# LSTM weights kept in their own buffer, their later splits and the expert weights' splits traded in time, and another order of loads

## The chip, the cores and the metric

The kernel runs on all 8 cores of one Trainium2 chip. Each core takes 4 of the 32 batches and nothing is exchanged between cores. The metric is the device time of the slowest core in microseconds (us). A core has TensorE (PE; its weight loads are shown apart as PEld), VectorE (DVE), ScalarE (ACT), GpSimd (POOL) and SyncE (SP); every engine works through its own list of instructions in order, and they meet through semaphores. DMA queues bring data from the device memory into SBUF.

## The reference

```python
x = x + gnn(layernorm(x))          # x: 32 batches x 256 tokens x 128
x = x + ffn(layernorm(x))

def gnn(x):
    h = relu(einsum('ts,bsh->bth', adj, x @ Wg0 + bg0))
    h = relu(einsum('ts,bsh->bth', adj, h @ Wg1 + bg1))
    for p in range(1, 5):                       # windows of p tokens
        last = lstm_last(Wih[p-1], Whh[p-1], bih[p-1], bhh[p-1], windows(h, p))
        h[:, last token of each window] = last  # the next p reads this
    return h

def ffn(x):                                     # 32 experts, hidden width 32, top 1
    idx = argmax(x @ router_w.T + router_b)
    h = relu(x @ W1[idx] + b1[idx])
    return relu(h @ W2[idx] + b2[idx])
```

The window length p=1 is one LSTM step, p=2 two, p=3 three, p=4 four, and each p reads what the one before has written.

## The kernel before

A core has 1024 tokens (4 batches of 256). The first part is the graph part, four batches side by side, each through these units: `t` transposes the batch on TensorE (ScalarE copies it out), `w` multiplies by the centred Wg0 (VectorE scales by the layer norm's 1/std and adds the bias), `y` is the first product with the adjacency matrix (ScalarE does the relu), `z` multiplies by Wg1 (VectorE adds the bias), `a` is the second product with the adjacency matrix (ScalarE and VectorE make the relu's result). A name such as `y0` is unit `y` of batch 0. The layer norm's statistics are `ls0` to `ls3` on VectorE and `lp0` to `lp3` (the power -1/2) on GpSimd.

Then come the LSTMs. `X` are the gate products of the input, `H` those of the hidden state, `G` the gate functions on ScalarE, `C` the new cell on VectorE, `T` its tanh on ScalarE, `K` the new h (two VectorE products) and `L` its low part. The first digit is the stream: 0 to 3 are p=1 of the four batches, 4 and 5 are p=2 of two batches each, 6 is p=3 and then p=4 for all; the second digit is the step. `X40` therefore reads the outputs of streams 0 and 1, `X50` those of 2 and 3, and `X60` all of p=2.

The expert part works on four blocks of 256 tokens with units that begin with `E`: transposes `Et` and `Ex`, router logits `El`, one-hot `Eo`, first layer `Ew` and `Eb`, its relu `Em`, second layer `Eq`; `Es`, `En` are the second layer norm, `Ep Eg Ec Er Eh` the pick of an expert. It fills TensorE's time between LSTM steps. `e11`, `e20` and so on on GpSimd add x to the finished h.

Matrix products that must be exact are done as three products of 32-bit pieces: a high part, rounded, and a low part, the difference. So each weight must be split before it is used: `lw0` to `lw6` for the seven LSTM matrices (ScalarE makes the high part, VectorE the low one) and `ew0` to `ew3` for four quarters of the expert weights (ScalarE the high part, GpSimd the low one). `eb0` to `eb4` on VectorE and `eb` on ScalarE split the expert biases, `b1` spreads one of them.

The order on every engine is written out by hand in the table ORDER (line 160), one string of unit names for each engine; the engine loops over its string. The loads are all issued by SyncE in the order of lines 370 to 384. In this kernel the raw LSTM weights lie in the buffer `gact` that later holds the gates (line 246), so the first gates wait until the raw weights under them are split (line 881). The raw expert weights are one load, and `ew0` to `ew3` all wait for it (line 816); `ew0` also splits the router. Eleven products of zeros (`warm`, line 530) run on TensorE at the start; `fill` (line 533) exists, and no string uses it.

Of the kernel before, what the change touches and what calls it, by code (L numbers as in the profile page):

```python
# [36 lines left out]
P = 128  # L37
# [96 lines left out]
def token_order():  # L134
# [7 lines left out]
    for p in (3, 4):  # L142
# [23 lines left out]
    "ACT":  # L166
# [3 lines left out]
    "DVE":  # L170
# [5 lines left out]
    "Pool":  # L176
        "const lp0 mask lp1 gbias lp3 lp2 e11 e13 e10 e12 ev0 ev1 p0 ew0 e20 e30 e23 e21 e22 e31 ew1 ew2 p1 e4 ew3 p2 p3",
# [3 lines left out]
def gnn_lstm_moe(nc, x_nat_d, xT_d, adjT_d, gnn_w_d, lstm_w_d, lstm_b_d, expert_w_d, expert_b_d, out_d, E, HE):  # L181
# [6 lines left out]
    with ctx:  # L188
        def sb(name, shape, dt=F32):
            return ctx.enter_context(nc.sbuf_tensor(name, shape, dt))  # L190
# [32 lines left out]
        x_t = sb("x_t", [P, GB, T])  # L223
        lw_hi, lw_lo = hi_lo("lw", [P, 7, 4 * P])
# [21 lines left out]
        lw_raw = gact[:, :, :, :].rearrange("p u q n -> p (u q n)")[:, 0:len(LSTM_WEIGHTS) * 4 * P].rearrange("p (j g) -> p j g", g=4 * P)  # L246
# [7 lines left out]
        x2T = sb("x2T", [P, TOK])  # L254
# [4 lines left out]
        xn2 = sb("xn2", [P, TILES, P])  # L259
# [20 lines left out]
        ew_loaded, eb_loaded, xT_loaded = sem("ew_loaded"), sem("eb_loaded"), sem("xT_loaded")  # L280
# [25 lines left out]
        N_WARM = 11  # L306
# [60 lines left out]
        def _(sp):  # L367
# [15 lines left out]
            sp.dma_start(xT[:, :], xT_d).then_inc(xT_loaded, 16)  # L383
            sp.dma_start(ew_raw[:, :], expert_w_d).then_inc(ew_loaded, 16)
# [7 lines left out]
        def _(pool):  # L392
# [33 lines left out]
            def expert_lo(n):  # L426
# [3 lines left out]
                if n == 0:  # L430
                    nc.gpsimd.tensor_tensor(router[:, 1, :], ew_raw[:, R_AT:R_AT + E], router[:, 0, :].bitcast(F32), ALU.subtract)
# [28 lines left out]
            def x2_more_p1(b):  # L460

                at = BLOCK + 21 * b
                pool.wait_ge(hf_ready[b], 1)
                main = h_of_p1[:, b, 192:252].rearrange("p (a c) -> p a c", c=6)[:, :, 0:5:4]
# [55 lines left out]
        def _(pe):  # L520
# [161 lines left out]
            def expert(kind, k, j=None):  # L682
# [13 lines left out]
                elif kind == "l":  # L696
# [3 lines left out]
                    pe.wait_ge(ew_lo_made[0], 1)  # L700
# [80 lines left out]
        def _(act):  # L781
# [4 lines left out]
            def setup(name):  # L786
# [28 lines left out]
                else:  # L815
                    act.wait_ge(ew_loaded, 16)
                    n = int(name[2])
                    c = slice(n * PIECE, n * PIECE + PIECE)
                    if n == 0:
                        hi_of(router[:, 0, :], ew_raw[:, R_AT:R_AT + E])  # L820
# [11 lines left out]

            def raw_weights_under(k):

# [310 lines left out]
```

## Time and profile before

| what | us |
|---|---|
| median of 3 runs (lowest, highest) | 94.67 (94.32, 94.68) |
| the profiled execution's own time | 94.95 |
| span of its slowest core, core 3 | 93.2 |
| spans of all cores | 91.9 to 93.2 |
| PE busy in the span | 83.6 |
| DVE, ACT, POOL busy | 68.9, 51.1, 27.1 |

The span runs from the first to the last instruction of one core; what is left to the execution's own time lies around it. Busy times say little where the stages differ: the graph part, the LSTM chain and the expert part have different limits, so the rows below cut the span into stretches. A row of the trace gives the start and the length in us, the engine, the line of the kernel, the instruction, what it writes and reads, and in brackets how long its engine had been idle and who ended that.

### The profile page before, as it was taken

How to read it: one execution, taken by the hardware profiler on the slowest of the kernel's cores; microseconds unless marked ns; L12 is line 12 of the kernel's file. 1: busy time of each engine (PE TensorE's matmuls, PEld its weight loads, DVE VectorE, ACT ScalarE, POOL GpSimd, SP SyncE). 2: the span in 40 equal slices, each digit the busy share in tenths (PEclk: the TensorE clock that was granted, in tenths of full speed). 3: DMA queues.
4: the chain of work that ended last, by engine and by line, in shares of the span. 5: the costliest groups of instructions: out<-in, count | busy, mean ns of one | idle time of the engine just before them, and what ended most of it. 6: DMA issues, size and time to landing. Idle time of an engine off the chain costs nothing.

```text
span 93.2 us, 1816 instructions; the slowest of 8 cores (91.9 to 93.2 us)
## 1 busy us (share of the span) xinstructions
PE 83.6 (90%) x599; PEld 73.6 (79%) x599; DVE 68.9 (74%) x190; ACT 51.1 (55%) x122; POOL 27.1 (29%) x61
## 2 busy tenths in 40 slices
PE   4989699999687899858999999999999999999980
PEld 1347578999467798757989898999999999998970
DVE  0305788999976999982988999887679769772830
ACT  4106349999689475909477395736362834405600
POOL 6665250000316990964730006530000003000000
PEclk9999999999999999999999999999999999999999
DMA  1797998930000000000000000000010000101001
GB/s 43 121 248 133 287 281 303 369 125 0 4 4 0 4 0 0 7 0 0 0 0 0 0 0 0 7 0 0 8 51 7 0 0 0 56 0 63 0 0 56
DMA packets 2715, 5.07 MB, mean 54 GB/s; under 512 B 433, under 2 KB 1810, under 8 KB 2578
## 3 DMA queue, kind: packets, MB, share of 16 engines
q1 hardware_dynamic: 2704, 4.96, 18.5%
q8 instruction: 5, 0.08, 0.4%
q14 instruction: 4, 0.03, 0.1%
q10 hardware_dynamic: 2, 0.00, 0.0%
HBM read 4.43 MB, written 0.52 MB: 53 GB/s over the span
## 4 chain that ended last, share of the span: by engine, by line
PE 66%; DVE 15%; DMA 5%; issue 5%; SPq 4%; ACT 2%; DVEq 0%
PE bank L523 12%; PE bank L524 11%; PE bank L525 11%; PE bank L541 7%; DMA eb_raw<-in_expert_b 5%; PE bank L738 5%; PE bank L666 3%; PE bank L661 3%; PE bank L662 3%; PE bank L672 2%; DVE hs_hi L1001 2%; PE bank L640 2%; PE bank L648 2%; SPq L372 2%; ACT gact L845 2%
## 5 line engine op out<-in xcount | busy, mean ns | idle before, releaser
L845 ACT ACTIVATE gact<-bank,gbias 128x256 f32<-128x256 f32 (+1 forms) x52 | 21.5, 490 | 13.2 <-PE bank L666 9.6
L443 POOL TENSOR_TENSOR x2T<-h_of_p,xT 128x64 f32<-128x64 f32 (+6 forms) x18 | 7.3, 427 | 26.2 <-DVE h_of_p L1002 26.2
L871 ACT ACTIVATE hm_hi<-bank 128x512 fp32r<-128x512 f32 x16 | 9.3, 595 | 5.9 <-PE bank L525 4.6
L902 DVE SCALAR_TENSOR_TENSOR hm_lo<-bank,hm_hi 128x512 fp32r<-128x512 f32 x16 | 10.7, 683 | 1.8 <-ACT hm_hi L871 1.8
L523 PE MATMUL bank<-xn2T_hi,ew_hi 128*128 128x256 f32 x32 | 11.2, 350 | 0.0
L523 PE MATMUL bank<-hm_hi,ew_hi 128*128 128x256 f32 x32 | 9.4, 295 | 0.0
L524 PE MATMUL bank<-xn2T_hi,ew_lo 128*128 128x256 f32 x32 | 9.0, 282 | 0.0
L525 PE MATMUL bank<-xn2T_lo,ew_hi 128*128 128x256 f32 x32 | 9.0, 281 | 0.0
L524 PE MATMUL bank<-hm_hi,ew_lo 128*128 128x256 f32 x32 | 8.9, 279 | 0.0
L525 PE MATMUL bank<-hm_lo,ew_hi 128*128 128x256 f32 x32 | 8.9, 279 | 0.0
L541 PE MATMUL bank<-adj_raw,yz 128*128 128x256 f32 x32 | 8.1, 387 | 0.9 <-DVE yz L963 0.9
L857 ACT ACTIVATE tc<-cell 128x256 f32<-128x256 f32 (+1 forms) x15 | 6.4, 433 | 4.4 <-DVE cell L982 2.4
L416 POOL TENSOR_TENSOR ve<-mv,eps 128x2 f32<-128x2 f32 x8 | 2.4, 306 | 21.6 <-DVE mv L911 21.6
L661 PE MATMUL bank<-hs_hi,lw_hi 128*128 128x256 f32 (+1 forms) x28 | 7.8, 304 | 0.5 <-DVE hs_hi L1001 0.5
L738 PE MATMUL bank<-ohT,b_sel 128*128 128x256 bf16 x32 | 7.8, 278 | 0.1
L662 PE MATMUL bank<-hs_hi,lw_lo 128*128 128x256 f32 (+1 forms) x28 | 7.4, 290 | 0.0
L541 PEld LDWEIGHTS bank<-adj_raw,yz 128*128 128x128 f32 x32 | 5.6, 189 | 2.0 <-issue 1.5
L907 DVE BATCH_NORM_STATS2 st<-x_nat 128x6 f32<-128x128 f32 x8 | 1.9, 283 | 6.6 <-DMA x_nat<-in_x_nat 6.6
L523 PE MATMUL bank<-hb_hi,lw_hi 128*128 128x256 f32 (+1 forms) x20 | 6.1, 303 | 0.3 <-ACT gact L845 0.3
L523 PEld LDWEIGHTS bank<-xn2T_hi,ew_hi 128*128 128x128 f32 x32 | 6.2, 195 | 0.0
L523 PEld LDWEIGHTS bank<-hm_hi,ew_hi 128*128 128x128 f32 x32 | 6.1, 190 | 0.0
L524 PEld LDWEIGHTS bank<-xn2T_hi,ew_lo 128*128 128x128 f32 x32 | 6.1, 191 | 0.0
(139 smaller groups left out, 243.2 us busy)
## 6 DMA issues: line engine op xcount, KB each, us to landing
gact<-in_lstm_w SPq DMA_DIRECT2D x3, 512.0 KB, 7.8
ew_raw<-in_expert_w SPq DMA_DIRECT2D x1, 1040.0 KB, 12.3
x_nat<-in_x_nat SPq DMA_DIRECT2D x4, 128.0 KB, 4.2
xT<-in_xT SPq DMA_DIRECT2D x1, 512.0 KB, 11.1
out_x<-x_nat SPq DMA_DIRECT2D x4, 128.0 KB, 1.8
adj_raw<-in_adjT SPq DMA_DIRECT2D x1, 256.0 KB, 4.7
gact<-in_lstm_w SPq DMA_DIRECT2D x1, 256.0 KB, 5.3
gw_raw<-in_gnn_w SPq DMA_DIRECT2D x2, 64.0 KB, 3.3
```

The costliest lines, as they stand in the source:

```text
L443: nc.gpsimd.tensor_tensor(view(x2T[:, at:at + n]), h, view(xT[:, at:at + n]), ALU.add)\
L523: nc.tensor.matmul(o, w_hi, r_hi, start=start, stop=False)
L524: nc.tensor.matmul(o, w_lo, r_hi, start=False, stop=False)
L525: return nc.tensor.matmul(o, w_hi, r_lo, start=False, stop=stop)
L541: mm = nc.tensor.matmul(o, src(k), adj_raw[:, k * T:k * T + T], start=(k == 0), stop=(k == KT - 1))
L661: nc.tensor.matmul(gate_ps(k, i, q), lw_hi[:, w, c], hs_hi[:, u // 2, 0:N], start=False, stop=False)
L662: nc.tensor.matmul(gate_ps(k, i, q), lw_lo[:, w, c], hs_hi[:, u // 2, 0:N], start=False, stop=False)
L738: mm = nc.tensor.matmul(o, b1_sel[:, e, :].rearrange("p e h -> p (e h)"), ohT[:, cols(k)], start=not ahead, stop=ahead and n == QP - 1)
L845: nc.scalar.activation(gact[:, BUFFER[k], q, 0:N], gate_ps(k, i, q), ACT.Tanh if q == G_ else ACT.Sigmoid, bias=gbias[:, b:b + 1]).then_in ...
L857: nc.scalar.activation(tc[:, u, 0:N], cell[:, u, 0:N], ACT.Tanh).then_inc(tanh_ready[k], 1)
L871: nc.scalar.activation(hm_hi[i % NHM][:, :], mid_bank(k, j)[:, :], ACT.Relu).then_inc(hm_hi_ready, 1)
L902: return nc.vector.scalar_tensor_tensor(out=dst, in0=src, scalar=0.0, in1=hi.bitcast(F32), op0=ALU.max, op1=ALU.subtract)
```

## The change

The raw LSTM weights get a buffer `lw_raw` of their own, so the first gates no longer wait for the splits (room is made by letting two later tensors reuse `x_t` and `h1`). The expert weights are loaded in two halves between the LSTM weights instead of after them, and x transposed (`xT`) comes ahead of the last two LSTM loads. The router is split with quarter 2 instead of quarter 0. The start has 4 products of zeros of 512 columns and then pairs of 256 columns (`fi26` is two of them in bank 6) between the first units. All four order strings are new.

```diff
@@ ORDER (the start of the strings; the rest moves too)
     "PE":
-        "warm t0 wc t1 bb t2 t3 w0 w1 w3 y0 y3 y1 w2 z3 z1 y2 a1 z0 a3 X10 a0 X30 z2 X00 a2 X20 X40 X50 Et0 X41 H41 X51 "
+        "warm fi26 bb wc t0 fi26 w0 fi26 fi26 fi26 y0 t1 t2 fi26 fi26 w1 w2 t3 y1 w3 z0 z1 y3 a1 a0 y2 z3 X10 z2 X00 a2 "
+        "a3 X20 X30 X40 X50 Et0 X41 H41 X51 Ex0 H51 El0 Ew01 Ew00 X60 Eo0 X61 Et1 Eb00 H61 Eb01 Ex1 X62 El1 H62 Eb02 Eq00 "
...
     "Pool":
-        "const lp0 mask lp1 gbias lp3 lp2 e11 e13 e10 e12 ev0 ev1 p0 ew0 e20 e30 e23 e21 e22 e31 ew1 ew2 p1 e4 ew3 p2 p3",
+        "const mask lp0 lp1 lp2 gbias lp3 ew0 ew1 ew2 e11 e13 e10 e20 e12 ev0 p0 ev1 e30 e23 e21 e22 e31 p1 e4 p2 ew3 p3",
@@ buffers
+        lw_raw = sb("lw_raw", [P, 7, 4 * P])
-        lw_raw = gact[:, :, :, :].rearrange("p u q n -> p (u q n)")[:, 0:len(LSTM_WEIGHTS) * 4 * P].rearrange("p (j g) -> p j g", g=4 * P)
-        x2T = sb("x2T", [P, TOK])
+        x2T = x_t[:, :, :].rearrange("p b t -> p (b t)")
-        xn2 = sb("xn2", [P, TILES, P])
+        xn2 = h1[:, :, :].rearrange("p b (j d) -> p (b j) d", d=P)
@@ semaphores and constants
-        ew_loaded, eb_loaded, xT_loaded = sem("ew_loaded"), sem("eb_loaded"), sem("xT_loaded")
+        ew_loaded, eb_loaded, xT_loaded = sems("ew_loaded", 2), sem("eb_loaded"), sem("xT_loaded")
-        N_WARM = 11
+        N_WARM = 4
@@ loads on SyncE
                 sp.dma_start(lw_raw[:, j, :], lw_v[:, j, :]).then_inc(lw_loaded[p - 1], 16)
-            sp.dma_start(xT[:, :], xT_d).then_inc(xT_loaded, 16)
-            sp.dma_start(ew_raw[:, :], expert_w_d).then_inc(ew_loaded, 16)
+                if p == 1:
+                    sp.dma_start(ew_raw[:, 0:W2_AT], expert_w_d[:, 0:W2_AT]).then_inc(ew_loaded[0], 16)
+                elif p == 2:
+                    sp.dma_start(ew_raw[:, W2_AT:R_AT + E], expert_w_d[:, W2_AT:R_AT + E]).then_inc(ew_loaded[1], 16)
+                    sp.dma_start(xT[:, :], xT_d).then_inc(xT_loaded, 16)
@@ expert_lo (GpSimd), and the same on ScalarE
-                if n == 0:
+                if n == 2:
                     nc.gpsimd.tensor_tensor(router[:, 1, :], ew_raw[:, R_AT:R_AT + E], router[:, 0, :].bitcast(F32), ALU.subtract)
@@ router logits (PE)
-                    pe.wait_ge(ew_lo_made[0], 1)
+                    pe.wait_ge(ew_lo_made[2], 1)
@@ setup (ScalarE)
-                    act.wait_ge(ew_loaded, 16)
                     n = int(name[2])
+                    act.wait_ge(ew_loaded[n // 2], 16)
@@ first gates (ScalarE)
                     if int(name[1]) < PAIR0:
                         act.wait_ge(gbias_made, 1)
-                        for j in range(raw_weights_under(int(name[1]))):
-                            act.wait_ge(lw_lo_made[j], 1)
```

VectorE at the start of the program, before: `st1` and `mv1` are the statistics, `eb_part` is the expert bias's first piece, `yz` from bank 0, 2 and 6 are units `w0`, `w1` and `w3`.

```order
L911 BN_AGGR mv1<-st1 128x2 x2
L951 CAST eb_part<-eb_raw 96x192
L963 SCALAR_TENSOR_TENSOR yz<-bank0,rs1,bias_all 128x128 x2
L963 SCALAR_TENSOR_TENSOR yz<-bank2,rs1,bias_all 128x128 x2
L963 SCALAR_TENSOR_TENSOR yz<-bank6,rs1,bias_all 128x128 x2
L907 BN_STATS st1<-x_nat 128x6 x2
```

And now (the first row is `ls0`; the statistics of the other three batches stand in the place of the dots):

```order
L908 BN_AGGR mv1<-st1 128x2 x2
L960 SCALAR_TENSOR_TENSOR yz<-bank0,rs1,bias_all 128x128 x2
L904 BN_STATS st1<-x_nat 128x6 x2
...
L960 SCALAR_TENSOR_TENSOR yz<-bank2,rs1,bias_all 128x128 x2
L960 SCALAR_TENSOR_TENSOR yz<-bank6,rs1,bias_all 128x128 x2
L948 CAST eb_part<-eb_raw 96x192
L966 TENSOR_TENSOR yz<-bank0,bias_all 128x256
```

Unit `w0` has moved from behind three statistics and the bias piece to the second place, and the bias piece stands behind `w3`.

ScalarE in the graph part, now (`ew_hi` and `lw_hi` are high parts of expert and LSTM weights, `hin_hi` from bank 3 and 1 are `a1` and `a0`, `h1` from bank 7 and 5 are `y3` and `y2`):

```order
L833 ACTIVATE h1<-bank3 128x256
L788 CAST ew_hi<-ew_raw 128x512 x2
L788 CAST lw_hi<-lw_raw 128x512 x2
L835 ACTIVATE hin_hi<-bank3 128x256
L833 ACTIVATE h1<-bank7 128x256
L835 ACTIVATE hin_hi<-bank1 128x256
L788 CAST lw_hi<-lw_raw 128x512
L833 ACTIVATE h1<-bank5 128x256
L788 CAST router<-ew_raw 128x32
```

Before, seven LSTM splits stood between these units and no expert split; now three LSTM and three expert splits do, and the other four LSTM splits stand between the gates of p=2 and p=3.

VectorE where p=2 ends and p=3 begins, now (`b1_sel` is `b1`, the two `lw_lo` are `lw5` and `lw4`, `cell` is `C60`, `hs_hi` belongs to `K60`):

```order
L938 COPY b1_sel<-eb_cat 96x1024
L1035 TENSOR_REDUCE best<-cand 128x2
L1039 TENSOR_TENSOR oh4<-cand,best 128x256
L895 TENSOR_TENSOR lw_lo<-lw_raw,lw_hi 128x512
L979 TENSOR_TENSOR cell<-gact 128x340
L895 TENSOR_TENSOR lw_lo<-lw_raw,lw_hi 128x512
L998 TENSOR_TENSOR hs_hi<-gact,tc 128x340
```

Before, neither `b1_sel` nor an `lw_lo` stood here.

## Rows read from the trace of the kernel before

**Rows 1.** The page: the span of the slowest core.

```profile
span 93.2 us, 1816 instructions; the slowest of 8 cores (91.9 to 93.2 us)
```

**Rows 2.** Stretches: start:end length, PE PEld DVE ACT POOL busy, clock, DMA share, GB/s.

```profile
0.00:10.90 10.90, 8.31 (x35) 4.40 (x36) 3.12 (x16) 3.13 (x8) 6.60 (x26) 1.00 0.70 156
10.90:24.00 13.10, 13.07 (x79) 11.45 (x79) 12.34 (x35) 11.17 (x29) 1.52 (x3) 1.00 0.63 211
24.00:28.50 4.50, 2.96 (x19) 2.41 (x19) 3.95 (x11) 3.24 (x10) 1.06 (x3) 1.00 0.01 2
28.50:40.70 12.20, 10.03 (x78) 9.27 (x79) 11.21 (x33) 7.85 (x20) 8.62 (x17) 1.00 0.01 2
40.70:46.75 6.05, 5.69 (x38) 5.13 (x38) 3.95 (x12) 3.17 (x7) 4.21 (x5) 1.00 0.00 0
46.75:90.50 43.75, 43.55 (x352) 40.95 (x352) 33.93 (x88) 22.52 (x51) 5.10 (x8) 1.00 0.03 10
```

**Rows 3.** The chain that ended last, in order of time: start, length, what.

```profile
4.92 5.04 DMA eb_raw<-in_expert_b
9.99 0.06 DVE eb_part L951
10.91 3.00 PE bank L541 x12
18.89 0.11 PE bank L524
```

**Rows 4.** Timeline of the first 18 us, five engines.

```profile
1.31 4.73 PE L531 MATMUL bank<-zeros 128*128 128x512 bf16 x11 [1.31 <-POOL zeros L395]
4.17 0.72 POOL L418 TENSOR_TENSOR rs<-ve,half_neg 128x2 f32<-128x2 f32 x1
4.85 1.27 POOL L437 TENSOR_SCALAR_AFFINE_SELECT b_sel<-zeros 128x1024 bf16<-128x1024 bf16 x1
5.39 1.84 SPq L382 DMA_DIRECT2D gact<-in_lstm_w  x4
7.22 0.69 PE L554 MATMUL bank<-bias_row,ones_row 1*128 1x256 f32 x2
8.15 0.49 DVE L907 BATCH_NORM_STATS2 st<-x_nat 128x6 f32<-128x128 f32 x2 [0.61 <-DMA x_nat<-in_x_nat]
8.67 0.25 DVE L911 BATCH_NORM_AGGREGATE mv<-st 128x2 f32<-128x6 f32 x2
12.66 0.62 ACT L784 CAST lw_hi<-gact 128x512 fp32r<-128x512 f32 x1 [1.04 <-DMA gact<-in_lstm_w]
15.01 1.08 ACT L804 COPY eb_cat<-eb_part 32x192 bf16<-32x192 bf16 x3
15.96 1.28 DVE L898 TENSOR_TENSOR lw_lo<-gact,lw_hi 128x512 fp32r<-128x512 f32 x2
17.16 0.42 DVE L941 COPY b_sel<-eb_cat 96x1024 bf16<-96x1024 bf16 x1
```

**Rows 5.** DMA issues: what, size of one, us from issue to landing.

```profile
gact<-in_lstm_w SPq DMA_DIRECT2D x3, 512.0 KB, 7.8
```

**Rows 6.** Timeline of the LSTM stretch: ScalarE, VectorE and GpSimd.

```profile
25.92 1.23 ACT L845 ACTIVATE gact<-bank,gbias 128x256 f32<-128x256 f32 x3 [0.68 <-PE bank L648]
31.78 0.41 DVE L1002 TENSOR_TENSOR hf<-gact,tc 128x256 f32<-128x256 f32 x1
32.94 1.29 POOL L432 TENSOR_TENSOR ew_lo<-ew_raw,ew_hi 128x512 fp32r<-128x512 f32 x1
33.44 1.07 DVE L1001 TENSOR_TENSOR hs_hi<-gact,tc 128x256 fp32r<-128x256 f32 x1
39.81 0.22 DVE L1038 TENSOR_REDUCE best<-cand 128x2 f32<-128x64 f32 x1
44.73 1.60 POOL L432 TENSOR_TENSOR ew_lo<-ew_raw,ew_hi 128x512 fp32r<-128x512 f32 x1 [1.75 <-ACT ew_hi L784]
45.78 0.91 DVE L898 TENSOR_TENSOR hs_lo<-hf,hs_hi 128x340 fp32r<-128x340 f32 x1
```

More of the change, by code:

```diff
@@ L463, in x2_more_p1 @@
                 pool.wait_ge(hf_ready[b], 1)
+                pool.wait_ge(xT_loaded, 16)
                 main = h_of_p1[:, b, 192:252].rearrange("p (a c) -> p a c", c=6)[:, :, 0:5:4]
@@ L815, in setup @@
                 else:
-                    act.wait_ge(ew_loaded, 16)
                     n = int(name[2])
+                    act.wait_ge(ew_loaded[n // 2], 16)
                     c = slice(n * PIECE, n * PIECE + PIECE)
-                    if n == 0:
+                    if n == 2:
                         hi_of(router[:, 0, :], ew_raw[:, R_AT:R_AT + E])
@@ L831, in gnn @@
                     nc.scalar.activation(hin_hi[:, b, :], src, ACT.Relu).then_inc(gnn_hi[b], 1)
-            def raw_weights_under(k):
-                first, last = BUFFER[k] * 4 * WIDEST, BUFFER[k] * 4 * WIDEST + O_ * WIDEST + T - 1
-                return min(last // (4 * P) + 1, len(LSTM_WEIGHTS)) if first < len(LSTM_WEIGHTS) * 4 * P else 0
             def gates(k, i):
@@ L933, in head @@
                     c = slice(u * PIECE, u * PIECE + PIECE)
-                    if u == 0:
+                    if u == 2:
                         lo_of(router[:, 1, :], ew_raw[:, R_AT:R_AT + E], router[:, 0, :])
```

21 rows, old and new, of the table ORDER are left out of this document.

## The prediction

> **What bounds the kernel now.** I read the page first [rows 1], then the busy times by stretch [rows 2], then the chain that ended last from its beginning [rows 3], then the timeline where the chain is not on TensorE [rows 4 to 6]. The reader should see three regimes. From 46.75 us on TensorE is busy for all but 0.2 of 43.75 us [rows 2]: what starts earlier there ends earlier by as much, and nothing else helps. From 24.0 to 46.75 it is busy for 18.68 of 22.75 (2.96, 10.03 and 5.69); here the LSTM chain over ScalarE, VectorE and back sets the pace, and VectorE is close to full from 28.5 to 40.7 (11.21 of 12.20). From 10.9 to 24.0 TensorE is full again with the graph part (13.07 of 13.10). Before that it waits: the chain [rows 3] goes from the expert bias's load, which lands at 9.96, over its first piece on VectorE at 9.99, to `y0` at 10.91. VectorE works in order and `w0` stands behind that piece. So the start is late by a load that the graph part does not need.
>
> The profiled execution took 94.95 us, 0.28 above the median of 94.67, with a span of 93.2. I work against 94.95 and take 0.28 off at the end.
>
> **The start, up to y0.** The bias piece leaves the path; what is late next? The 4 zero products cost 0.43 each (4.73 / 11 [rows 4]) instead of 11 of them, so they end at 1.31 + 1.72 = 3.0 instead of 6.0. That is 512 columns in 0.43 us, the 1.2 GHz level, although the row of the stretch shows 1.00 [rows 2]; later 256 columns take 0.11 [rows 3], the 2.4 GHz level. The fills, `bb`, `wc` and `t0` follow; with 0.69 for `bb` [rows 4], the same again for the other two and for the fills, all at least once at the low level, I put their end at about 5.5 (an estimate), ScalarE's three copies at 6.0 and `w0`'s products at 6.6. GpSimd does its mask first (1.27) and then the power (0.72): 3.3 + 1.3 + 1.0 = 5.6, no limit. VectorE's `w0` then ends at 7.3 and `y0` starts at 7.5, after six fills that fit in between. Gain: 10.9 - 7.5 = 3.4. Bounds: 4.4 if nothing but the first loads limits it, 2.0 if the low clock level lasts through `w0` and the fills.
>
> **The graph part, y0 to the end of the last adjacency product.** Before: 13.1 us, TensorE full. Behind `y0` there now also stand three transposes, three `w` units in place of one and four fills: 6 x 0.11 + 8 x 0.11 + 4 x 0.11 = 2.0 us more. One LSTM product unit less stands ahead of the last adjacency product (`X30` is behind it): 9 x 0.11 = 1.0 less. That is 14.1 if TensorE never waits, and I find little waiting: `y1` at 10.5 waits for `ls1` (behind `w0`, 7.4 + 0.75, 0.49 and 0.25 by [rows 4]) and its power (another 1.0), with `t1`, `t2`, `w1`, `w2`, `t3` before it. The stretch ends at 7.5 + 14.1 = 21.6 instead of 24.0. Gain: 2.4. What hides the splits here: ScalarE does `ew0`, `ew1`, `lw0`, `lw1` (0.62 each [rows 4]) while TensorE does `w3`, `z0`, `z1`, `y3`, `a1`; they end at about 15.1, `a1`'s product at 14.8, and the results of `a1` and `y3` are wanted by `z3` at 16.7 and `X10` at 17.1. The cover is about 0.8 us. The halves arrive in time if the queue delivers bytes in the order of issue: the first expert half stands where `lw1` and `lw2` stood, whose data came at 12.66 [rows 4], and these two now stand where the third LSTM load stood, 5.39 + 2 x 0.46 + 7.8 = 14.1 [rows 4, 5].
>
> **First LSTM, 24.0 to 28.5 before (`X50`).** Now `X20` and `X30` both stand behind the last adjacency product (1.0 more), two gate groups of 1.23 [rows 6] follow one another on ScalarE, then two tanh, and `X50` needs both. I get 26.7 for its start instead of 28.5. Gain: 1.8.
>
> **p=2, 28.5 to 40.7 before (`X60`).** Added on ScalarE: `lw3` ahead of `G40`, `lw4` ahead of `G50`, `lw5` ahead of `T51` (0.62 each) and the three bias copies ahead of `T41` (1.08 [rows 4]); `ew0` and `ew1` go (1.2). Added on VectorE: one split of 0.64 (half of 1.28 [rows 4]). GpSimd has one more piece (`e20`) ahead of the first block's transpose. Taken off: GpSimd's expert split, beside which VectorE's first half of `K50` took 1.07, where the product after the like unit `K40` took 0.41 [rows 6]: 0.66 back. The copies before `T41` overlap the three cell operations (3 x 0.41), so about 0.5 of them shows. On the path I count 0.6 (`lw3`, `lw4`: half of them) + 0.5 - 0.66 - 0.22 for a step of the pick [rows 6] that now follows `K51`: +0.2. `X60` at 39.1. Gain: 1.6. Bounds: if all that is added on ScalarE were on the path (2.9, less 1.2), 1.8 - 1.7 = 0.1; if it all hid, 1.8 + 0.66 + 0.22 = 2.7.
>
> The slow rows lie exactly beside GpSimd's splits: 33.44 to 34.51 against 32.94 to 34.23, and 45.78 to 46.69 against 44.73 to 46.33 [rows 6]. The Trainium skill says why, and it speaks against this change too: in "SBUF — State Buffer", section "SBUF: two separate sides", a VectorE operation with two SBUF inputs and a GpSimd operation that reads SBUF exclude each other for the whole instruction. The trace agrees in both places. By that rule `lw0` and `lw1` on VectorE now wait for `ew0` to `ew2` on GpSimd, up to 1.29 each, and 93.4 would become 96.0 if both were wholly on the path; without the rule nothing is lost there. I count nothing, because `lw0` would end at 16.5 and `X10` starts at 17.1.
>
> **p=3's first step, 40.7 to 46.75 before.** VectorE gets `b1` (0.42) and two splits (1.28) between `K51` and `K60`. It was busy for only 3.95 of 6.05 [rows 2], so the 2.1 free could cover the 1.7; but they stand ahead of `C60` and `K60`, and I count a quarter, 0.45. `L60` gets back 0.4 of its 0.91, since like products took 0.41 at three quarters of the width [rows 6]. Bounds: +1.7 and -0.4. `H61`'s low products start at 45.2. Gain: 1.55. `Eb01` (two products, 0.24) had been done by then before and is owed: 1.3 remain.
>
> **From there to the end.** TensorE full, the same products: 1.3 stay. Sum: -3.4 + 1.0 + 0.6 + 0.2 + 0.05 + 0.25 = -1.3. The profiled execution: 94.95 - 1.3 = 93.65; as a median 93.35, said as 93.4. The first gates' waits on the raw weights in `gact` go at no gain: the gate row of stream 2, which waited for all seven splits, follows TensorE [rows 6], and the last split had ended before (the stretch to 24.0 holds them all).
>
> **Rivals.**
> - The LSTM stretch takes back the start's gain. For: VectorE has 0.99 us free in 12.2 [rows 2], and 4 splits (2.6), `b1` (0.4) and two bias pieces (0.6) move into it, 3.6 in all; 1.1 of lock time goes. Of the other 2.5 the forecast has little on the path; with half of it there the time is 93.4 + 1.2 = 94.6, no change, with all of it 95.9. Against: the splits stand where VectorE waits for gates, and before as now most of the chain's waits are on gates.
> - TensorE stays at 1.2 GHz longer because the unbroken 4.73 us are replaced by pieces with waits between. If it lasts through `y0` (four records of 0.25, 3.00 / 12 by [rows 3]) and the six fills (0.11): 1.0 + 0.66 more, of which the fills' part hides behind `w0`: 93.4 + 1.0 = 94.4. Against: fills stand in every gap.
> - On the other side: the loads in ScalarE's way. ScalarE is in order, and `ew0` to `lw1` stand ahead of `a1`, `y3`, `a0`. If `lw1`'s load lands later than 14.1, each microsecond beyond the cover of 0.8 delays the graph part by one. From 14.1 + 0.8 + 1.3 = 16.2 on nothing is gained, from 16.7 it is slower; at 17.5 the cost is 2.6 and the time 96.0. For: SyncE's queue carries all loads, and before only the bias piece waited for it on the path. Against: the third LSTM load came at 14.1 behind just as many bytes, and the order of issue ahead of it is unchanged.
> - The new strings do less well in the full part: 0.5 us of TensorE idle there leaves 93.9.
>
> **How the numbers follow.** What a measurement of this kernel can tell from no change is about 0.5%, 0.47 us: faster is below 94.2, slower above 95.1. The forecast, 93.4 with its own range of 92.4 to 94.1, has 0.58; the fourth rival, 93.9, 0.07; the first 0.16 (0.05 faster, 0.08 no change, 0.03 slower); the clock 0.10, no change; the loads 0.09, slower. Faster 0.58 + 0.07 + 0.05 = 0.70, no change 0.08 + 0.10 = 0.18, slower 0.03 + 0.09 = 0.12. The range that holds it 8 times in 10 is 92.4 to 95.0.
>
> **What would show it.** Right: `y0` near 7.5 with VectorE's `w0` as releaser; the end of the last adjacency product near 21.6; `X60` near 39.1; `K50`'s first half near 0.4; full TensorE from 45 on. Wrong: ScalarE waiting for a load ahead of `a1` beyond 15.1; 0.43 us rows or doubled adjacency products after 8 us; VectorE without a gap from 26 to 42 and `X60` at 40 or later; TensorE idle in the last 45 us.

## The result: slower by 2.9%, and the profile after

The changed kernel takes 97.38 us (median of 4 runs, 97.05 to 97.62); the kernel before, in the same comparison, 94.58 (94.32 to 94.68). The ratio is 1.029, with a 95% interval of 1.026 to 1.032. Times here and below are medians of all executions; ratios leave out those that took over 1.5% longer than the fastest of the same kernel. The forecast was 93.4. The profiled execution took 97.54 us with a span of 95.8, where the forecast's sum has 93.2 - 1.3 = 91.9.

The cores come first here. The first view gives the span of each core and its mean granted TensorE clock.

```profile
core 0: 95.8 us, clock 0.982
core 1: 93.7 us, clock 1.000
...
core 4: 95.4 us, clock 0.982
core 5: 93.9 us, clock 1.000
core 6: 94.9 us, clock 0.982
```

Two losses must be told apart: all cores lost against the forecast, and three (0, 4 and 6) lost some 1 to 2 us more, at a lower mean clock. In each of the four runs it was three or four cores, not always the same. The stretches of core 0 answer [rows 2] (columns as there):

```profile
0.00:8.70 8.70, 7.26 (x24) 4.20 (x25) 1.62 (x8) 2.50 (x5) 4.61 (x21) 1.00 0.74 149
8.70:25.00 16.30, 15.50 (x92) 13.33 (x90) 10.78 (x34) 9.64 (x25) 6.79 (x11) 1.00 0.62 193
...
29.00:32.00 3.00, 2.26 (x14) 1.61 (x12) 2.85 (x7) 2.58 (x7) 2.00 (x5) 0.88 0.00 0
32.00:36.00 4.00, 3.77 (x23) 3.77 (x24) 3.01 (x11) 1.69 (x5) 3.31 (x5) 0.66 0.00 0
...
46.00:90.00 44.00, 43.40 (x352) 41.04 (x350) 35.81 (x96) 23.42 (x53) 5.48 (x9) 1.00 0.02 7
```

The last stretch is as full as before: what was lost was lost ahead of 46 us. From 29 to 36 the granted clock falls to 0.88 and 0.66, although TensorE is busy for 6.03 of these 7 us. The timeline of core 0 (start, length, engine and line; rows of TensorE, VectorE and GpSimd in order of time) shows the places:

```profile
6.47 1.19 PE L571 MATMUL bank<-wc,x_t 128*128 128x128 f32 x4
7.46 1.49 PE L540 MATMUL bank<-zeros 128*128 128x256 bf16 x6
8.74 1.91 PE L545 MATMUL bank<-adj_raw,yz 128*128 128x256 f32 x4
10.45 0.78 PE L566 MATMUL bank<-ident,x_nat 128*128 128x128 f32 x4
...
15.24 2.52 POOL L435 TENSOR_TENSOR ew_lo<-ew_raw,ew_hi 128x512 fp32r<-128x512 f32 x2 [3.05 <-ACT ew_hi L788]
15.34 1.29 DVE L948 CAST eb_part<-eb_raw 96x192 bf16<-96x192 f32 x1
16.55 0.74 DVE L966 TENSOR_TENSOR yz<-bank,bias_all 128x256 f32<-128x256 f32 x2
17.35 2.86 PE L545 MATMUL bank<-adj_raw,yz 128*128 128x256 f32 x12 [0.68 <-DVE yz L966]
20.91 0.25 DVE L948 CAST eb_part<-eb_rest 96x192 bf16<-96x192 f32 x1
...
28.65 0.48 PE L652 MATMUL bank<-hp_lo,lw_hi 128*128 128x256 f32 x2 [1.01 <-DVE hp_lo L895]
33.36 0.41 PE L527 MATMUL bank<-hp_hi,lw_hi 128*128 128x256 f32 x1
43.18 0.39 PE L644 MATMUL bank<-hb_hi,lw_hi 128*128 128x340 f32 x1 [0.33 <-DVE hb_hi L998]
```

The same places on core 1, whose clock did not fall:

```profile
7.46 1.25 PE L540 MATMUL bank<-zeros 128*128 128x256 bf16 x6
8.57 1.10 PE L545 MATMUL bank<-adj_raw,yz 128*128 128x256 f32 x4
9.51 0.60 PE L566 MATMUL bank<-ident,x_nat 128*128 128x128 f32 x4
16.24 2.86 PE L545 MATMUL bank<-adj_raw,yz 128*128 128x256 f32 x12 [0.68 <-DVE yz L966]
41.07 0.39 PE L644 MATMUL bank<-hb_hi,lw_hi 128*128 128x340 f32 x1 [0.35 <-DVE hb_hi L998]
```

Three things stand in these rows. **First**, `y0` (four products) takes 1.91 on core 0 and 1.10 on core 1: TensorE leaves its low level (1.2 GHz, where products of 256 zero columns start 0.21 apart and not 0.11) after 10 us on core 0, at about 8.4 on core 1. In the kernel before it had left it between 4.2 and 6.8 on seven cores, in the eleven unbroken products [rows 4] or right behind them, and by 7.9 on core 4. This is called the late rise below. **Second**, on both cores VectorE's cast of the bias takes 1.29 beside GpSimd's split and not 0.25, as the like cast at 20.91 does. `z0` and `z1` stand behind it, and TensorE waits 0.68 for them. **Third**, on core 0 a product of the p=2 part takes 0.41 where the usual row has 0.28; from 31.3 to 34.6 such rows are 0.21 apart, not 0.12. This is called the drop.

Four points of time tell where each core stands, for the two kernels and for runs that follow below (us; the end of the last adjacency product is its row's start and length):

| kernel, core | `y0` starts | last adjacency product ends | `X60` starts | span |
|---|---|---|---|---|
| before, 3 (slowest) | 10.91 | 23.98 | 40.72 | 93.2 |
| before, 0 | 9.84 | 23.01 | 39.76 | 92.1 |
| forecast | 7.5 | 21.6 | 39.1 | 91.9 |
| after, 0 (slowest) | 8.74 | 24.95 | 43.18 | 95.8 |
| after, 1 | 8.57 | 23.83 | 41.07 | 93.7 |
| cast moved, 2 | 8.58 | 22.90 | 40.36 | 92.9 |
| cast moved and fills, 2 | 8.65 | 22.89 | 40.17 | 92.8 |
| cast moved and fills, 3 | 8.74 | 24.08 | 41.35 | 93.9 |
| 6 zero products, 2 | 7.52 | 21.84 | 39.10 | 91.6 |
| 6 zero products, 6 | 9.01 | 25.27 | 42.55 | 95.2 |
| bias from memory, 0 | 7.63 | 21.95 | 39.21 | 91.9 |
| bias from memory, 4 (slowest) | 8.60 | 22.92 | 40.17 | 92.9 |

From `X60` to the end every row takes 52.3 to 52.8. So the table's first three columns are the whole story.

### The profile page after: what moved, and what is told of

It reads as the page before. It is cut to its first block, busy times and chain, and to the rows that moved or that the text cites. A ratio compares the mean times of both kernels' runs of the same rounds, so it can differ in the third digit from the quotient of the medians.

```text
span 95.8 us, 1828 instructions; the slowest of 8 cores (93.7 to 95.8 us)
## 1 busy us (share of the span) xinstructions
PE 86.5 (90%) x606; PEld 77.3 (81%) x606; DVE 67.9 (71%) x190; ACT 51.0 (53%) x122; POOL 26.4 (28%) x61
## 4 chain that ended last, share of the span: by engine, by line
PE 56%; issue 13%; DVE 12%; POOL 8%; ACT 7%; POOLq 0%; DVEq 0%
PE bank L527 10%; PE bank L528 9%; PE bank L529 9%; POOL ew_lo L435 4%; ACT gact L844 4%; POOL x_t L446 4%; PE bank L742 3%; PE bank L545 3%; PE bank L540 3%; PE bank L665 3%; PE bank L666 3%; PE bank L571 2%; PE bank L676 2%; PE bank L670 2%; PE bank L535 2%
## 5 line engine op out<-in xcount | busy, mean ns | idle before, releaser
L844 ACT ACTIVATE gact<-bank,gbias 128x256 f32<-128x256 f32 (+1 forms) x52 | 21.4, 492 | 13.6 <-PE bank L670 10.3
L446 POOL TENSOR_TENSOR x_t<-h_of_p,xT 128x64 f32<-128x64 f32 (+6 forms) x18 | 7.6, 454 | 20.4 <-DVE h_of_p L999 20.4
L527 PE MATMUL bank<-xn2T_hi,ew_hi 128*128 128x256 f32 x32 | 11.2, 349 | 0.0
L545 PE MATMUL bank<-adj_raw,yz 128*128 128x256 f32 x32 | 8.9, 419 | 0.8 <-DVE yz L966 0.7
L419 POOL TENSOR_TENSOR ve<-mv,eps 128x2 f32<-128x2 f32 x8 | 1.9, 238 | 25.1 <-DVE mv L908 25.1
L545 PEld LDWEIGHTS bank<-adj_raw,yz 128*128 128x128 f32 x32 | 6.2, 207 | 2.3 <-DVE yz L966 1.1
L960 DVE SCALAR_TENSOR_TENSOR yz<-bank,rs,bias_all 128x128 f32<-128x128 f32 x8 | 2.4, 344 | 7.4 <-PE bank L571 7.4
```

Source lines behind the costliest of these rows:

```text
L446: nc.gpsimd.tensor_tensor(view(x2T[:, at:at + n]), h, view(xT[:, at:at + n]), ALU.add)\
L527: nc.tensor.matmul(o, w_hi, r_hi, start=start, stop=False)
L545: mm = nc.tensor.matmul(o, src(k), adj_raw[:, k * T:k * T + T], start=(k == 0), stop=(k == KT - 1))
L844: nc.scalar.activation(gact[:, BUFFER[k], q, 0:N], gate_ps(k, i, q), ACT.Tanh if q == G_ else ACT.Sigmoid, bias=gbias[:, b:b + 1]).then_in ...
```

## The experiments

Theories: **A**, the granted level at the start (late rise) is what the change loses, and sets up the later drop; **B**, GpSimd's splits hold up VectorE's bias cast on the path; **C**, waits in the LSTM part let the clock drop. Rival: the splits moved into the LSTM part overload it. Ratios are to the kernel before, run beside each. Beside the first four runs it took 95.45, with one core at a clock of 0.98 in 8 of 19 executions; beside the others it took 94.5 to 94.8. So the ratios of the first three are 0.5 to 0.8% too low against the later ones, and the times compare better.

**Eleven zero products instead of 4.**

```diff
-        N_WARM = 4
+        N_WARM = 11
```

> The changed kernel with 11 unbroken zero products at the start instead of 4, nothing else. Theory A (the granted level of TensorE's clock, late because of the short, broken start, is what the change loses): the eleven end at 5.3 to 5.9 us as in the kernel before; y0 starts 0.6 to 1.0 us later than in the changed kernel (about 9.4) but takes 1.1 us on all cores, so t1 starts near 10.4, as on the changed kernel's late cores; no core drops to the low level near 30 us, the cores lie within 1.3 us of one another, the slowest X60 is at about 41.3 and the time is about 95.7. Theory C (the drop comes from the waits of X40 and X50 alone, whatever the start): two to four cores still drop for about 3.4 us and the time stays at 97.4 or becomes 98. Rival (LSTM stretch overloaded by the moved splits): the same on all cores, X60 near 41.3 without a drop as with one, time within 0.5 of 97.4.

Measured: 97.15 us (the changed kernel: 97.38), ratio 1.020 (1.013 to 1.027). `y0` takes 1.10 on all cores and no core of four executions is below 0.996, but `y0` starts at 9.1 to 10.2. The forecast of A was right on the clock and too low on the time by 1.5: what the longer start gives back, it costs itself. The waits of X40 and X50 are unchanged (1.01, 0.35, 0.35) and no clock dropped, so C in its plain form fails here.

**The bias cast moved on VectorE.**

```diff
-w1 w3 eb0 z0 z1 w2 lw0 a1 eb1 a0 lw2
+w1 w3 z0 z1 w2 lw0 a1 eb0 a0 eb1 lw2
```

> The changed kernel with the first two expert bias pieces moved on VectorE from ahead of z0 to behind a1. Theory B (GpSimd's ew_lo holds up the bias cast, and this stands on the path of the graph part): the 0.67 us wait of TensorE for z0 goes, X60 comes 0.5 to 0.7 us earlier on every core; if the drop of the clock stays on some cores the time is about 96.8, otherwise 94.9. Rival (VectorE's next operation with two SBUF inputs, lw0, is held up in the same place, or the LSTM stretch takes the gain back): within 0.3 of 97.4.

Measured: 95.77, ratio 1.007 (1.004 to 1.010). Core 2, whose clock did not drop (TensorE, GpSimd and VectorE; compare core 1 above):

```profile
14.46 3.69 PE L545 MATMUL bank<-adj_raw,yz 128*128 128x256 f32 x16
15.37 2.95 POOL L435 TENSOR_TENSOR ew_lo<-ew_raw,ew_hi 128x512 fp32r<-128x512 f32 x2 [3.18 <-ACT ew_hi L788]
17.84 0.60 DVE L948 CAST eb_part<-eb_raw 96x192 bf16<-96x192 f32 x1
```

TensorE's wait is gone (16 products follow one another), and from `y0` to the end of the last adjacency product it takes 14.32 instead of 15.26. The cast still meets the end of GpSimd's second split, at 18.32, and takes 0.60. B holds, at 0.94 us, more than its forecast of 0.5 to 0.7. The time fell by 1.6, also more than forecast (96.8 with the drop left): on the slowest core `X60` comes at 41.47 instead of 43.18. One to five cores per execution still show 0.98, but in the profiled one those with the latest rise (3 and 7) are not among them, as they were in the changed kernel. Why they fall together there and not here is not shown.

**Fills in TensorE's waits.**

```diff
-        "a3 X20 X30 X40 X50 Et0 X41
+        "a3 X20 X30 X40 fi32 X50 fi36 Et0 X41
@@ gates_x, ahead of the wait for the low part
+                    if i == 0 and k in (PAIR0, PAIR1):
+                        fill(*((8, 2) if k == PAIR0 else (3, 6)))
```

> The changed kernel with 17 zero products of 256 columns put into TensorE's waits of X40, X50 and Et0 (8, 3, 3 and 3), which cost at most 0.3 us in all where a wait is shorter than its fills. Theory C (the clock drops on some cores because TensorE waits there): no core below 1.000, the 3.4 us of doubled product spacing near 31 to 35 us go, the slowest core ends near 94.0 to 94.3 and the time is 95.6 to 96.1. Theory A in its strict form (the late start alone decides which cores drop): the same cores drop for as long and the time is 97.4 to 97.7.

Measured: 96.46, ratio 1.012 (1.003 to 1.021). No core below 0.998 in four executions. On core 0, whose `y0` again took 1.91, the stretch from the last adjacency product to `X60` is 17.26 and not 18.23: the drop is worth 1.0 us, and the fills remove it without removing the late rise. So the strict form of A fails too. The time is above C's forecast of 95.6 to 96.1, since the slowest cores (0 and 2, 94.8 and 94.9) are now the two with the latest rise.

**The kernel before with the bias piece moved.**

```diff
-ls0 ls1 ls3 eb0 w0 w1 w3 ls2 lw0 eb1
+ls0 ls1 ls3 w0 w1 w3 ls2 lw0 eb0 eb1
```

> The kernel before with only the first expert bias piece moved on VectorE behind lw0. The step of the prediction (y0 is late by the bias load): y0 of the slowest core comes 1.0 us earlier, and the time is 93.5 to 93.9. Rival (on six of the eight cores y0 started at 9.7 to 9.9, right behind the twelve w products, and the bias load was late on core 3 alone): the other cores keep their times, core 4 (93.0 us, late by its x loads) becomes the slowest, and the time is 94.3 to 94.6, no change.

Measured: 95.63 beside 95.45, ratio 0.9995 (0.994 to 1.005). No gain, as the rival says. The chain of [rows 3] was that of one core: on six others `y0` started at 9.7 to 9.9, on five of them right behind the `w` products, on core 5 after a wait of 0.47 for the bias piece. Now `y0` starts at 9.6 to 10.1 on all cores, but an earlier start also meets the next load. ScalarE and TensorE of core 4:

```profile
12.97 0.62 ACT L784 CAST lw_hi<-gact 128x512 fp32r<-128x512 f32 x1 [2.23 <-DMA gact<-in_lstm_w]
14.01 1.13 PE L576 MATMUL bank<-gw_raw,h 128*128 128x128 f32 x8 [0.88 <-ACT h L829]
```

`z3` waits for a relu that stands behind an LSTM split on ScalarE, and the split waits for its weights. Six cores wait 0.2 to 0.9 us there.

**Both repairs together.** (The diffs of the second and third run.)

> The changed kernel with both repairs: the bias pieces behind a1 and 17 zero products in TensorE's waits. Theory (the loss is the sum of VectorE's held-up bias cast, 0.93 us of the graph part, and of the clock's drop, 0.6 to 1.0 us on the dropping cores): the two add up; y0 8.6 to 8.7, last adjacency product ends at 22.9 to 23.7, X60 at 40.2 to 41.0, spans 92.8 to 93.5, time 94.6 to 95.3, that is a ratio of 0.985 to 0.99 against the run with the bias pieces alone. Rival (the drops come whatever is done, or the fills cost what they save): 95.8 as with the bias pieces alone.

Measured: 95.74, ratio 1.011 (1.009 to 1.014). Missed (94.6 to 95.3 was forecast): the two do not add up on the slowest core. Five of the cores (span, clock):

```profile
core 2: 92.8 us, clock 1.000
core 3: 93.9 us, clock 0.996
core 4: 93.9 us, clock 1.000
...
core 6: 92.6 us, clock 1.000
core 7: 93.5 us, clock 1.000
```

Cores 3, 4 and 7 are those with `y0` at 1.91, 1.91 and 1.73; the other five end at 92.6 to 93.0 (the kernel before: 91.9 to 93.2). What the slowest cores still lose is the late rise.

**Another order in the p=2 part.**

```diff
-X40 fi32 X50 fi36 Et0 X41 H41 X51
+X40 fi32 X50 X41 Et0 H41 X51
-C40 lw3 Es0 K40 C50 L40 En0 K50 C41 L50 K41 Ex0
+C40 lw3 K40 L40 C50 Es0 K50 L50 En0 C41 K41 Ex0
-lw4 G50 T50 G41 eb T41
+lw4 G50 T50 eb G41 T41
-e11 e13 e10 e20 e12 ev0 p0 ev1 e30
+e11 e13 e10 e12 ev0 p0 ev1 e20 e30
```

> As the run with both repairs, and four moves in the p=2 part: X41 ahead of Et0 on TensorE, K40 and L40 ahead of the first block's moments on VectorE (L50 ahead of En0), the three bias copies ahead of G41 on ScalarE, and e20 behind the first block's adds on GpSimd, as in the kernel before. Theory (that stretch is longer than before by GpSimd's added piece ahead of Et0, 0.5 us of wait at Et0, and by the copies ahead of T41): X60 comes 0.5 to 1.0 us earlier after the last adjacency product (16.3 to 16.8 us instead of 17.25 to 17.45) and the time is 0.5 to 1.0 below the run with both repairs, about 94.0. Rival (VectorE and ScalarE, full there, set the pace whatever the order): within 0.3 of it.

Measured: 96.05, ratio 1.015 (1.012 to 1.018). Missed: slower than the run with both repairs, and the stretch from the last adjacency product to `X60` takes 17.75 instead of 17.28. On core 2 (GpSimd's and VectorE's timeline):

```profile
29.30 1.60 POOL L454 CAST hb_hi<-hp_hi 128x512 fp32r<-128x512 f32 x1
29.83 1.36 DVE L1000 TENSOR_TENSOR hs_hi<-gact,tc 128x256 fp32r<-128x256 f32 x1
```

The first half of `K40`, moved ahead, now lies beside GpSimd's `ev0` and takes 1.36 where it took 0.39. The repair made a second case of B.

**The kernel before with 23 fills in its waits.**

```diff
-t0 wc t1 bb
+t0 wc fi46 t1 bb
-X20 X40 X50 Et0 X41 H41
+X20 X40 fi42 X50 Et0 X41 fi36 H41
-Ew01 Ew00 X60
+Ew01 Ew00 fi107 X60
@@ gates_x, ahead of the wait for the low part of X40
+                        fill(2, 2)
```

> The kernel before with 23 zero products of 256 columns in TensorE's waits: four behind wc, two in X40, four ahead of X50, three ahead of H41, ten ahead of X60. Nothing else. Theory (waits in the LSTM part let the clock fall, in the kernel before too, on some core in about half of its runs on this chip, where its times reach from 94.57 to 96.19): no core below 0.99 in any run, all times between 94.4 and 94.9, ratio 0.990 to 0.996. Rival (the kernel before loses nothing to the clock): ratio 1.00 and the same spread.

Measured: 94.60 beside 94.68, ratio 1.001 (0.998 to 1.003), one of ten runs at 95.44. Missed: the kernel before lost nearly nothing to the clock in this comparison (one core of 13 executions at 0.98), so there was next to nothing to win.

**The kernel before with 4 zero products.**

```diff
-        N_WARM = 11
+        N_WARM = 4
```

> The kernel before with 4 unbroken zero products at the start instead of 11, nothing else. Theory A (the short start brings about the late rise, and with it the later drop): y0 no earlier than before by more than 0.3 us, records at the low spacing until 8 us or later, several cores at a clock of about 0.98 with a stretch at the low level in the LSTM part; time 0.5 to 1.5 above the kernel before. Rival (only the changed order with its short fills matters): the same time as before within 0.4.

Measured: 96.73, ratio 1.022 (1.019 to 1.026). Core 3, timeline of TensorE:

```profile
7.37 1.22 PE L554 MATMUL bank<-bias_row,ones_row 1*128 1x256 f32 x2
9.43 2.77 PE L567 MATMUL bank<-wc,x_t 128*128 128x128 f32 x12
11.99 4.06 PE L541 MATMUL bank<-adj_raw,yz 128*128 128x256 f32 x12
```

The bias product takes 1.22 and not the 0.69 of [rows 4], the `w` products 2.77 and not 1.50, the twelve adjacency products 4.06 and not 3.00 [rows 3], and `y0` starts at 11.2 to 12.6 on the eight cores. That one number costs 2%. A was right on the late rise; its time (0.5 to 1.5 above) was too low, and the drop that it foretold on several cores came on one of 32.

**More zero products, fewer fills** (three runs on top of both repairs, with 11, 8 and 6 products).

```diff
-warm fi26 bb wc t0 fi26 w0 fi26 fi26 fi26 y0
+warm bb wc t0 fi26 w0 fi26 fi26 y0
```

> The run with both repairs, with 11 unbroken zero products at the start and the two fills behind them and two of the six behind w0 taken out. Theory (what is left of the loss is the late rise of the clock, which makes y0 and what follows it 0.2 to 1.1 us longer, by core): y0 starts at 8.8 to 9.9 and takes 1.10 on every core, from y0 to the last adjacency product 12.4 us on every core, X60 40.4 to 41.5, time 94.9 to 95.8. Rival (something else of the start's order costs that time): y0's duration differs by core as before and the time stays at 95.7 or above.

> As the run with both repairs, with 8 unbroken zero products, without the two fills behind them and two of the six behind w0. Theory of the late rise: the eight end at 4.8 and the clock rises in or right after them on every core, as it did between 4.7 and 6.8 in the kernel before; y0 starts at 8.3 to 9.0 and takes 1.10; X60 39.9 to 40.6 and the time is 94.2 to 94.9, no difference from the kernel before or slightly below. Rival (eight are too few and the rise still comes at 8 to 10 on some cores): one or more cores with y0 at 1.5 to 1.9, time 95.5 to 95.8.

> The same with 6 zero products. By the theory of the late rise y0 at 8.3 to 8.7, and on some cores it is still at the low level (1.5 to 1.9); the slowest X60 is at about 41.0 and the time 95.0 to 95.7. Rival (the number of zero products does not matter once the fills are gone): as the run with 8, within 0.2.

Measured: 98.34, 97.66 and 97.03, ratios 1.038, 1.029 and 1.024 (each within 0.006). All three forecasts missed, and on the same side: with fewer fills some cores are early and others very late (one, three and three cores with `y0` at 2.0). With 6 products, core 2 and core 6, timeline of TensorE:

```profile
5.93 0.68 PE L571 MATMUL bank<-wc,x_t 128*128 128x128 f32 x4 [0.33 <-ACT x_t L833]
7.52 1.10 PE L545 MATMUL bank<-adj_raw,yz 128*128 128x256 f32 x4 [0.47 <-DVE yz L962]
```

```profile
6.91 1.19 PE L571 MATMUL bank<-wc,x_t 128*128 128x128 f32 x4
9.01 2.05 PE L545 MATMUL bank<-adj_raw,yz 128*128 128x256 f32 x4
11.70 1.06 PE L540 MATMUL bank<-zeros 128*128 128x256 bf16 x4
```

Core 2 comes within 0.3 of the forecast in every column of the table. Core 6 stays at the low level until 13.2 us, although it has no wait like the 0.33 and 0.47 of core 2. More zero products in front did not prevent this.

**Without the bias product** (on top of both repairs, with 6 zero products). `bb` spreads one row over 128 partitions, with a single row of weights. Here the bias is laid out on all partitions in the device memory and loaded as it is; `bb` and its copy fall away. The fills are moved, and the bias load is issued behind the load of ScalarE's table.

```diff
-            bias_row[:, :], gnn_w_d[0:1, 2 * P:4 * P]
+            bias_all[:, :], gnn_w_d[:, 2 * P:4 * P]
-warm fi26 bb wc t0 fi26 w0 fi26 fi26 fi26 y0
+warm t0 wc fi46 w0 fi66 y0
-loads table bb wc t0 t1
+table loads t0 wc t1
-        N_WARM = 4
+        N_WARM = 6
```

> The run with both repairs, with 6 unbroken zero products at the start, and without the product that spreads the bias rows (bb, one row of weights, 1.15 us at the low level) and its copy on ScalarE: the bias comes on all 128 partitions from the memory. Order: t0, wc, four fills, w0, six fills, y0. Theory (the clock rises late where such thin products and few fills stand between the zero products and y0): the clock has risen by 8.1 on all cores, y0 starts at 6.9 to 8.1 and takes 1.10 to 1.3, X60 38.7 to 39.9, time 93.0 to 94.2. Rival (the clock's rise depends on the number of unbroken zero products alone): about half of the cores stay at the low level until 13 as with 6 and 8 products before, time 96.5 to 97.5.

> The same with 9 unbroken zero products. Theory: all cores have risen by y0, which starts at 7.6 to 8.6 and takes 1.10; X60 39.2 to 40.3, time 93.6 to 94.5. Rival as before: one core or more at the low level until about 13, time 96.5 to 98.

And `bb` left in, with 6 zero products and more fills (`warm bb fi46 wc t0 fi46 w0 fi66 y0`):

> As the run with 6 zero products, with bb left in and the fills put back and two more (four behind bb, four behind t0, six behind w0). Theory (few fills were the cause of the late rise in the runs with 6, 8 and 11 products): the rise comes by 10.4 on all cores as in the changed kernel, y0 starts at 8.3 to 9.9 and takes 1.1 to 1.9, the slowest X60 is at 41.2 to 41.9 and the time 95.5 to 96.2. Rival (bb by itself is the cause): some cores stay at the low level until 13 as in those runs, time 97 to 98.

Measured: without `bb` 94.35, ratio 0.993 (0.990 to 0.996); with 9 products 94.52, 0.996 (0.994 to 0.999); with `bb` and more fills 96.09, 1.011 (1.007 to 1.016). In the first two `y0` takes 1.10 on every core profiled. In the third no core is at the low level beyond 10.4, as forecast, but `y0` starts at 9.6 to 9.8. So with `bb` left in, more fills end the very late rise of core 6 above, and `y0` is late by what they take. Without `bb`, and with as many fills behind `t0` and `wc` and behind `w0`, the clock rises at 4.9 to 7.0 and not at 8.3 to 10.3. A run with neither `bb` nor the added fills was not made, so what each of the two does for the very late rise is not separated. The slowest core of the first:

```profile
5.55 0.66 PE L571 MATMUL bank<-wc,x_t 128*128 128x128 f32 x4
8.60 1.10 PE L545 MATMUL bank<-adj_raw,yz 128*128 128x256 f32 x4 [1.74 <-DVE yz L962]
```

TensorE now waits 1.74 for VectorE's `w0`, and that for the bias load until 7.85. This version is faster than both kernels, and a little slower than its forecast of 93.0 to 94.2.

**The bias load earlier, and in two halves** (the second run has `loads table more t0 wc t1`, with the two layers' biases apart).

```diff
-table loads t0 wc t1
+loads table t0 wc t1
```

> As the run with the bias from the memory and 6 zero products, with the bias load issued ahead of the load of ScalarE's table (at 0.7 instead of 1.75 us). There VectorE's w0 waited for the bias until 7.85 us on the slowest core and y0 started at 7.6 to 8.6. Theory (the bias load is now what y0 waits for): y0 0.5 to 1.0 us earlier on the late cores, 6.9 to 7.8, and the time 0.4 to 0.9 lower, about 93.6. Rival (the first piece of x or GpSimd's power is right behind the bias, or the bias now delays the x load): within 0.3 of 94.35.

> The same with the bias in two loads, the first layer's half ahead of the table load and the second's behind it. Theory: the half that w0 needs lands earlier still, by up to 0.3 us, and less of the queue stands beside x's first piece: time 0 to 0.3 below the run with one early load. Rival (the landing is mostly fixed time and not bytes): the same within 0.2.

Measured: 95.07 and 94.12 beside 94.70, ratios 0.992 (0.987 to 0.998) and 0.993 (0.990 to 0.996). The first missed both its forecasts: its twelve times spread from 93.56 to 95.58, no core's clock is below 0.99 in any of them, and the median is above the kernel before, whatever the ratio. The rival had named a cause that the trace shows: on five of the eight cores profiled the first piece of x is there only at 4.1 to 4.6 us, and at 3.3 to 3.6 on all cores without the early load. With two loads that is so on one core, and there is no gain over 0.993 that can be told. `y0` does start earlier, at 6.8 to 8.0 with two loads, but something else is late then on one core. Its ScalarE and TensorE (it has the earliest `y0`):

```profile
6.81 1.10 PE L545 MATMUL bank<-adj_raw,yz 128*128 128x256 f32 x4 [0.25 <-DVE yz L964]
13.81 1.14 ACT L790 CAST ew_hi<-ew_raw 128x512 fp32r<-128x512 f32 x2 [2.02 <-DMA ew_raw<-in_expert_w]
16.31 0.62 ACT L790 CAST lw_hi<-lw_raw 128x512 fp32r<-128x512 f32 x1 [0.85 <-DMA lw_raw<-in_lstm_w]
17.63 0.68 PE L580 MATMUL bank<-gw_raw,h 128*128 128x128 f32 x4 [1.24 <-ACT h L837]
```

The split of the LSTM weights now waits for their load until 16.3 on ScalarE, ahead of the relu that `z3` needs, and TensorE waits 1.24: the prediction's rival on the loads, here only once the start is early.

**The faster version without the fills in the LSTM part.** (The diff of the third run taken back.)

> The run with the bias from the memory and 6 zero products, without the 17 zero products in the waits of X40, X50 and Et0. Theory C (those waits let the clock drop wherever they fall badly): some cores show a clock of about 0.98 in most executions, the drop costs 0.6 to 1.0 us there, and the time is 0.5 to 1.0 above the run with the fills (ratio to the kernel before 0.998 to 1.004). Rival (an early and even rise at the start is enough, as in the run with 11 products, where the same waits of 1.01 and 0.35 us stood and no core dropped): no core below 0.99 and the ratio stays at 0.993.

Measured: 94.81, ratio 1.001 (0.999 to 1.003). In nine of ten executions one to three cores show 0.98, and on the profiled one (core 2) the stretch from the last adjacency product to `X60` takes 18.02, on the other seven 17.2 to 17.3. C holds here: the fills are worth 0.8% by the ratios, 0.5% by the times (94.35 and 94.81). Why no core dropped with 11 zero products, with the same waits, stays open.

## Why the prediction was wrong

It missed the slowest core's span by 3.9 us: 1.24 at `y0`, 2.11 in the graph part (16.21 instead of 14.1), 0.73 in the LSTM part (18.23 instead of 17.5), and -0.2 behind it.

- **The start.** The step "all at least once at the low level" put the fills' end at 5.5 and `y0` at 7.5; on core 0 it came at 8.74. On no core of the changed kernel had the clock risen by 8, and the price taken for `bb`, 0.69 [rows 4], is a row at the high level: at the low level it takes 1.22. Where the clock rose early, on core 2 of the run with 6 products, the order of events was as told, with `w0` on VectorE as the releaser of `y0` at 7.52. The lower bound of the gain, 2.0, "if the low clock level lasts through `w0` and the fills", is what came: 10.91 - 8.74 = 2.2. I took 3.4, between the bounds, with no row for when the level ends; the unbroken products of [rows 4] were the only one, and I had just removed them. The second rival named this and priced it at 1.0; on the slowest core it is 2.2, with the 0.95 below.
- **The gain was measured on the wrong core.** The 3.4 us were counted from 10.91 of core 3. On six cores `y0` had started at 9.7 to 9.9, and the run that removes the bias piece alone shows no gain at all. "The start is late by a load" was the last wait on one core of eight; the per-core view would have told it before. So even without the cast and the drop the new order gains nothing: core 2 of the run with both repairs starts `y0` 1.2 earlier than core 0 of the kernel before, but needs 1.1 more for the graph part (the work moved behind `y0`) and 0.5 more for the LSTM part, and ends at 92.8 beside 92.1.
- **The graph part.** Its 14.1 without waits was right: 14.32 with the cast moved. The term "little waiting" failed as well: 0.94 for the held-up cast, and on core 0 0.95 more for the late rise (16.21 against 15.26 on core 1). I had weighed the lock between VectorE and GpSimd for `lw0` and `lw1` and not for `eb0`, which stands ahead of `z0` and has one input. The Trainium skill, page "SBUF — State Buffer", section "Who interferes with whom", names casts and copies among the VectorE operations that can take the port shared with GpSimd, and says that the one that starts first holds it to its end. The trace agrees: the cast took 1.29 beside the split that GpSimd had begun at 15.24, 0.60 with the tail of one, 0.25 alone. `lw0` itself had slack, as I said.
- **The LSTM part.** Its sum (17.5 from the graph part's end to `X60`, 16.74 before) was good: 17.24 on core 1, though it left out `ew3` (0.62 on ScalarE), which now stands ahead of `G40`. The first rival, which gave it 0.16, did not come. What came instead, a drop of the clock on some cores worth 0.99 (18.23 against 17.24), stood in no part of the prediction.
- **`K50`'s first half** was to fall to 0.4; it still took 0.70, beside GpSimd's `ev1`. The splits left, a cast took their place.
- **The full part** came as told. **The loads** were never waited for: `ew0` at 14.55 followed the relu of `y1`.

So core 0's 3.9 us are about 2.2 of late rise (1.24 and 0.95), 1.0 of drop and 0.9 of held-up cast, less 0.2 elsewhere. The cast and the drop are each shown by the run that takes them away. The 0.95 are shown by comparing cores of one execution; the 1.24, which all cores have in common but for 0.17, by the run with 6 zero products, where the cores that rise early start `y0` at 7.5 to 7.8 and the others at 9.0. Why one core rises earlier than the next in the same execution stays open.

## What to carry to other kernels

Read the chain of waits on several cores before counting a gain: what one core waits for, the next may have long had, and behind the wait that goes there may be another load. Work that keeps TensorE's clock up is part of the critical path where it stands: after shortening it, look for the levels in the spacing of like rows, on every core. And when work moves to GpSimd, look at what VectorE does in the same microsecond, casts included.

## What the runs showed of the hardware that was not expected

- The column of the granted clock reads 1.00 for 0 to 8.7 us of the changed kernel, while like products are 0.21 apart there and 0.11 later. Row spacing shows the level, the column at the start does not; from 29 us on both agree (0.66 and 0.21).
- One program's cores can leave the low level at very different times. With `bb` (one row of weights) among the first products and few fills, some cores left it at 3.8 to 6.7 us and others at 8.5 to 14 (6, 8 and 11 zero products). With `bb` and more fills it was 8.3 to 10.3 on all cores; without `bb` and with more fills 4.4 to 7.3, on one core of 40 at 8.7.
- The clock fell back inside the LSTM part behind waits of 1.01, 0.35 and 0.34 us, from 31.3 to 34.6 on core 0. With 17 products of zeros in the waits (14 in one version) no core's clock was below 0.99, in 72 executions of eleven versions. With 11 zero products at the start it did not come either, with the waits as they were.
- A VectorE cast with one input, and a product with two, both stood until a GpSimd instruction that had begun before them ended (1.29 for 0.25, 1.36 for 0.39).
